# Attention blocks: 32 maxima matmuls in groups 1 to 9 in place of 1 to 12, and the turn of the row logits two groups earlier

## The edit

The 32 maxima of the next block are spread over groups 1 to 9 (three or four in a group), where they stood in groups 1 to 12 (two or three). A group can take a fourth maximum, issued behind the third. `less_max`, `turn`, `r_hi` and `r_lo` come at groups 10, 12, 12 and 13, where they came at 13, 14, 14 and 15. Nothing else changes; the work is the same.

```diff
@@ -180,10 +180,10 @@
-        MAX_COUNT = (0, 2, 2, 3, 2, 3, 3, 3, 3, 3, 3, 3, 2, 0, 0, 0)
+        MAX_COUNT = (0, 3, 3, 4, 4, 4, 4, 4, 3, 3, 0, 0, 0, 0, 0, 0)
         MAX_AT = [range(sum(MAX_COUNT[:g]), sum(MAX_COUNT[:g + 1])) for g in range(NG)]
 
-        HEIGHT_AT, HEIGHT_COPY_AT, LESS_AT, TURN_AT, R_HI_AT, R_LO_AT, TAKE_AT = 0, 1, 13, 14, 14, 15, 2
+        HEIGHT_AT, HEIGHT_COPY_AT, LESS_AT, TURN_AT, R_HI_AT, R_LO_AT, TAKE_AT = 0, 1, 10, 12, 12, 13, 2
@@ -642,6 +642,7 @@
                             scores(B, g, 1, sl)
                             if after and g == HEIGHT_AT:
                                 height_logits(B + 1, i + 1)
+                            one_max()
                             one_max()
                             one_max()
                             if g >= 2:
```

## The program it belongs to

```python
# per batch (2) and head (4): q, k, v of 64 channels over 64x64 = 4096 positions
attn = jnp.einsum('bnd,bdm->bnm', q, k) * SCALE + pos_embed_rel(q, height_rel, width_rel)
attn = jax.nn.softmax(attn, axis=-1)
out = jnp.einsum('bnm,bmd->bnd', attn, v)
x = x + out          # then the second layer, which the change does not touch
```

## Where the time went without the edit

| | |
|---|---|
| median of 3 runs | 6754.53 us (6735.71 to 6780.65) |
| profiled execution, its time / its span | 6746.53 us / 6744.9 us |
| busy: TensorE, VectorE, ScalarE, GpSimd | 91%, 62%, 42%, 60% |
| mean granted TensorE clock | 0.938 of full |
| TensorE busy from 1000 to 1400 us (attention) | 374.50 of 400 us |
| granted clock, 1010 to 1020 us / 1030 to 1040 us | 1.00 / 0.83 |
| length of a group with no maxima / two / three, 1000 to 1030 us | 2.60 / 3.05 / 3.42 us |

### Its profile

One profiled execution on the slowest core, in us unless ns is written; L12 is line 12 of the kernel. 1 busy time (PEld: TensorE's weight loads), 2 busy tenths in 40 slices (PEclk: granted clock), 3 DMA queues, 4 the chain that ended last, 5 costly groups with the idle time before them and its releaser, 6 DMA issues. The chain is left out here.

```text
span 6744.9 us, 70480 instructions
## 1 busy us (share of the span) xinstructions
PE 6156.4 (91%) x21072; PEld 3088.7 (46%) x21072; DVE 4167.6 (62%) x4745; ACT 2831.5 (42%) x3926; POOL 4052.7 (60%) x1865
## 2 busy tenths in 40 slices
PE   7999999999999799999999999978999999999997
PEld 3554555455555455545555555543333333333332
DVE  4553553554455455355455535526898898888889
ACT  2333333333333333333333333325555665665554
POOL 2664666466366366546736636644776677677666
PEclk8998999899899899899989989988999999999999
DMA  1000000000000000000000000021222222222222
GB/s 42 4 5 7 4 3 8 2 5 5 3 5 26 9 4 5 7 2 5 6 2 5 6 4 4 5 74 55 69 80 72 74 81 74 72 76 82 74 72 71
DMA packets 106476, 204.22 MB, mean 30 GB/s; under 512 B 19488, under 2 KB 20128, under 8 KB 104752
## 3 DMA queue, kind: packets, MB, share of 16 engines
q1 hardware_dynamic: 102784, 189.36, 9.1%
q0 software_dynamic: 3376, 11.01, 0.7%
HBM read 183.03 MB, written 17.30 MB: 30 GB/s over the span
## 5 line engine op out<-in xcount | busy, mean ns | idle before, releaser
L290 POOL TENSOR_TENSOR a_p_sum<-a_p_sum,a_probs 128x1024 f32<-128x1024 f32 x896 | 2156.6, 2407 | 905.7 <-ACT a_probs L369 882.3
L410 DVE TENSOR_REDUCE a_col_max<-a_mx 128x8 f32<-128x512 f32 x2048 | 1370.8, 689 | 1177.5 <-PE a_mx L556 1177.3
L369 ACT ACTIVATE a_probs<-a_scores 128x1024 f32<-128x1024 f32 x1024 | 1050.3, 1026 | 2118.4 <-PE a_scores L574 2116.9
L923 POOL TENSOR_TENSOR m_work<-m_du,m_work 128x1024 f32<-128x1024 f32 x512 | 1216.6, 2391 | 550.1 <-DVE m_work L1072 441.0
L1097 DVE TENSOR_TENSOR_SCAN m_work<-m_da,m_state,m_work 128x512 f32<-128x512 f32 x1024 | 1256.2, 1269 | 98.8 <-ACT m_da L1023 91.1
L585 PE MATMUL a_oa<-a_probs,a_v 128*64 128x512 f32 x4096 | 1111.1, 622 | 0.1
L1193 PE MATMUL m_yp<-m_work,m_ident 128*128 128x512 f32 x2048 | 1048.0, 635 | 0.0
L572 PE MATMUL a_scores<-a_m_hi,a_k_pos 128*128 128x512 f32 x2048 | 942.9, 460 | 11.2 <-DVE a_m_pos L433 11.2
L556 PE MATMUL a_mx<-a_k_pos,a_m_hi 128*128 128x512 f32 x2048 | 843.5, 441 | 4.2 <-DVE a_rh L404 4.2
L573 PE MATMUL a_scores<-a_m_lo,a_k_hl 128*128 128x512 f32 x2048 | 834.9, 408 | 0.0
L574 PE MATMUL a_scores<-a_m_pos,a_pos 128*128 128x512 f32 x2048 | 829.9, 405 | 0.0
(11 more groups left out here) (140 smaller groups left out, 5349.2 us busy)
## 6 DMA issues: line engine op xcount, KB each, us to landing
m_work<-b_rows SPq DMA_DIRECT2D x512, 256.0 KB, 3.2
a_xn<-x SPq DMA_DIRECT2D x2, 4096.0 KB, 16.2
a_x_res<-x SPq DMA_DIRECT2D x64, 128.0 KB, 2.7
x<-a_x_res POOLq DMA_DIRECT2D x64, 128.0 KB, 2.3
m_work<-x SPq DMA_DIRECT2D x2, 4096.0 KB, 14.8
m_x_in<-x SPq DMA_DIRECT2D x16, 512.0 KB, 3.7
m_x_res<-x SPq DMA_DIRECT2D x16, 512.0 KB, 4.7
out<-m_x_res SPq DMA_DIRECT2D x16, 512.0 KB, 4.2
```

Source lines behind the costliest of these rows:

```text
L290: nc.gpsimd.tensor_tensor(p_sum[:, sl, :, :], p_sum[:, sl, :, :], probs[:, g % RP, :, :], ALU.add).then_inc(sum_pool, 1)
L369: nc.scalar.activation(probs[:, g % RP, :, :], sc[:, g % 2, :, :], ACT.Exp).then_inc(exp_act, 1)
L410: nc.vector.tensor_reduce(col_max[:, qt, c * 8:(c + 1) * 8], mx[:, k % 2, :].rearrange("p (y x) -> p y x", x=WW), AX.X, ALU.max).then_inc( ...
L923: nc.gpsimd.tensor_tensor(h[:, st % HR, :, :], du[:, q, 2 * pair:2 * pair + 2, :], b_all[:, st % BR, :].unsqueeze(1).to_broadcast([P, 2, T ...
```

## Measured

The edit cost 1.4% of the run time.

| | before | after |
|---|---|---|
| median time of five runs | 6754.53 us (6735.71 to 6780.68) | 6844.32 us (6828.42 to 6885.38) |
| ratio after / before | | 1.0139, 95% interval 1.0087 to 1.0192 |
| profiled execution: span, mean granted TensorE clock | 6744.9 us, 0.938 | 6883.7 us, 0.949 |
| the 56 blocks that prepare a next one, summed | 3342 us | 3432 us |
| length of such a block | 60.33 us | 61.82 us |

The change makes the kernel 90 us slower. The profiled execution of after is its slowest one, 41 us over the median, so the two profiled executions differ by 139 us: 90 us in the 56 blocks, 14 us ahead of the first block and 21 us behind the attention layer, where nothing was changed, and the rest in the remaining blocks and between the heads. That the 56 blocks show the same 90 us as the medians is therefore agreement in size and no exact account.

The account below looks back on a forecast made before the run. The prediction took TensorE to set the pace in the attention blocks, so the change counts only through its waits. It summed 6754.5 + 200 - 132 - 30 to about 6792 us and predicted 6790 us, range 6710 to 6850.

Parts of the forecast that it names:

- The crowding: In groups of four maxima, TensorE waits 0.91 us more for a bank; net +3.6 us a block, +200 us.
- The turn's wait: At the turn, TensorE's wait for VectorE's less_max chain falls from 3.33 to about 1.0 us: -2.35 a block, -132 us.
- The clock behind the turn: Turn and first half of group 15 run at the lower level, costing 1.2 us a block; half goes, -30 us.

## Looking back

### Why the prediction was right in its time, and wrong inside

The kernel became 90 us slower (6754.5 to 6844.3 us), because each of the five groups that now hold a fourth maximum makes TensorE wait for a bank: such a group takes 4.33 us in place of 3.42 us. What the earlier turn was to earn against that mostly stayed away: TensorE's wait ahead of the turn fell only from 3.47 to 3.05 us. The forecast of 6790 us (range 6710 to 6850), some 38 us slower, had the right sign and too small a size. The measured time lies 6 us inside the upper end of the range, and its +1.4% falls in the class "slower by over 1%", which was given 0.27, and not in "within 1%", which was given 0.63. The forecast was a sum of three terms.

- **The crowding, forecast +3.6 us a block and +200 us: right.** The maxima alternate between two banks, and a fourth one behind the third needs the bank that the second one's reduction still reads. Measured in the traces: +3.43 us a block, 192 us in the 56 blocks, and about 3.9 us without the 0.5 us that group 3 gained from the clock. With the sums of GpSimd beside VectorE's chain ahead of the turn left out of both kernels, the crowded one is 3.8 us a block and 209 us slower. With the fourth maximum issued behind the weighing, TensorE's wait for the reductions falls from 116.0 to 6.1 us in all and each of the five groups by 0.4 to 0.7 us; the kernel stayed slower than before even so (ratio 1.0094, against 1.0139 for the change), for the reason named last below.
- **The turn's wait, forecast to fall from 3.3 to 1.0 us, -132 us: wrong, and this is the step that failed.** It took VectorE's chain ahead of the turn (six operations on pairs of inputs and a reduction) to be as long after the change as before, 8.9 us, so that one more group without maxima, 2.6 us, would hide that much more. The chain has no such length. Its six operations of 0.42 us read both inputs from SBUF, and nearly each one that meets a sum of GpSimd lasts until that sum ends (2.2 to 2.6 us). Beside three sums the chain took 8.9 us, beside four 10.9 us, and with the sums left out of the changed kernel 3.0 us. Before the change TensorE's own standstill at the turn left GpSimd without work after the third sum, so VectorE's last operation met none; the extra group brought a fourth sum. With that the chain has its full length: it also took 10.9 us in the kernel with the turn left at group 14, where GpSimd never stops. Three groups without maxima are 7.8 us, so about 3.1 us of it stay in view. The wait fell by 0.4 us, 24 us in all. The trace of before could have told: four operations in 5.36 us against a shortest one of 0.41 us, with GpSimd's sums ending just ahead of them. The Trainium skill, "SBUF — State Buffer", section "Who interferes with whom", states the rule: a VectorE instruction with two SBUF inputs contends with a GpSimd instruction that reads SBUF, and issue order decides who blocks. The traces agree (0.42 us against 2.2 to 2.6 us), also in that an operation which starts in the gap ahead of a sum keeps its 0.42 us.
- **The clock behind the turn, forecast as half of 1.2 us a block, -30 us: right in sign, but by luck.** The half was taken because a wait of 1 us might no longer bring the lower level. The wait stayed at 3.05 us. Before, the turn or the group behind it ran at the lower of the two clock levels (1.2 and not 2.4 GHz) in all 56 blocks; after, in 16 all the same. That the shorter wait did this is not shown: with three maxima in each group and again three groups without maxima ahead of the turn, the wait was 3.05 us too, and the lower level followed in 43 of 56 blocks. The turn fell from 1.55 to 0.97 us and the group behind it from 3.72 to 2.82 us: about -1.5 us a block, -83 us.

With the measured terms the sum closes: +192 - 24 - 83 = +85 us, against 90 us. The gain missing from the wait's term (108 us) was half made up by the clock (53 us). That is luck, and it is why the time fell inside the range all the same: with the wait's term alone put right, the forecast would have been 6900 us. That the crowded counts can pay if the chain is hidden whole is shown by the kernel with these counts and the turn left at group 14: its five groups without maxima cover the chain whole, the wait is zero, and it is 0.7% faster than the kernel before (0.9930, 0.9907 to 0.9954), though it pays for every fourth maximum.

Not settled: why a wait of about 3 us at the turn is followed by the lower level in some kernels and blocks and not in others, and why group 3 had it in a third of the blocks before and in none after, with no gap of TensorE ahead of it. The kernel with the fourth maxima behind the weighing lost most of its gain to this (1.9 us a block in the turn's group and the one behind).

### What to carry to other kernels

With two banks in turn, put no more productions in a row than the consumer keeps up with, or put the next one behind work as long as the consumer's pass (here the weighing, 1.08 us, against a reduction of 0.69 us). Count what each further one waits for, since TensorE at its limit pays it in full: here the second of a group cost 0.22 us, the third 0.37 us and the fourth 0.91 us. Before a chain on VectorE is given "one more group" to hide in, look at whether its operations come in two lengths in the trace, the long ones ending with an operation of another engine: then that engine holds them, and time given to the chain may give time to that engine too. Make the slack longer than the uncut chain (here four sums, 11 us) or take the other engine's work out of that stretch.

### What the runs showed of the hardware

- A VectorE operation of 64x256 elements with both inputs in SBUF takes 0.41 to 0.42 us alone and up to 2.6 us beside a GpSimd addition of 128x1024, which itself is stretched little (2.38 to 2.59 us). The held operation at the end of the chain ended 0.28 us after the sum (1008.69 and 1008.41 us). The reductions of `a_mx`, with their one input in PSUM, stayed at 0.69 us beside the same sums.
- Leaving GpSimd's three additions out of the kernel before took 5.5 us from a block of 60.3 us and 4.1% from the kernel, though GpSimd was busy for only 60% of the span and never appears as the releaser in the waits at the turn: the rows name VectorE.
- The granted clock fell from 2.4 to 1.2 GHz behind the turn in all 56 blocks after a standstill of 3.47 us; after one of 3.05 us in the changed kernel it was low in 16 of 56, after one of 3.05 us with three maxima in each group in 43 of 56, and after 3.0 to 3.3 us in the kernel with the fourth maximum behind the weighing in 47 of 56. What tells these cases apart was not tried; its size, up to 1.9 us a block, is that of the effects under study.
